# A two-layer cross-attention and feed-forward kernel: order of the quantisation's roundings, sign passes, own integers and first queries

## The diff under test

Four things are reordered or shared out anew; no arithmetic of the result changes.

1. VectorE rounds the sigmoid of chunk c+1 before it forms the product of chunk c. A wait of VectorE for its own reciprocal (`inv_ready`, 1) is dropped.
2. Of the first chunk's gate integers VectorE rounds 768 columns instead of 640, and ScalarE the other 256 instead of 384.
3. ScalarE takes the two sign passes between its three small factors, which wait for each other, instead of after them.
4. Of the three own chunks VectorE rounds two and ScalarE one, where it was one and two; and the queries of the first four heads are copied out as 1 and 3 heads, where it was 2 and 2. `max_scores` waits accordingly.

```diff
--- before.py
+++ after.py
@@ -173,7 +173,7 @@
         WFT_BANKS = (0, 1, 4)
         XQ_BANKS = (6, 5)
         NSQ_BANKS = (1, 2, 4)
-        Q_PARTS = ((1, 0, HH // 2), (2, HH // 2, HH // 2), (3, HH, HH))
+        Q_PARTS = ((1, 0, 1), (2, 1, HH - 1), (3, HH, HH))
         SCORE_BANKS = ((0, 1, 2), (0, 1, 6))
         ROW_BANKS = (6, 5)
         OUT_BANKS = (3, 2)
@@ -190,7 +190,7 @@
 
             return u == 1 and t < NB - 1
 
-        PQ_CUT = 5 * P
+        PQ_CUT = 6 * P
 
         def cols(h):
             return slice(h * HALF, (h + 1) * HALF)
@@ -479,8 +479,9 @@
 
             def max_scores(hd):
 
-                if hd in (0, HH // 2, HH):
-                    pe.wait_ge(q_hi_ready, 2 * hd // HH + 1)
+                for k in range(3):
+                    if hd == Q_PARTS[k][1]:
+                        pe.wait_ge(q_hi_ready, k + 1)
                 if hd >= 2:
                     pe.wait_ge(max_ready, hd - 1)
                 if hd == HH + 1:
@@ -779,18 +780,17 @@
                 t = slice(PQ_CUT if c == 0 else 0, T)
                 af(pq[:, c, t], act3[:, c, t], ACT.Copy, scale=qs[:, 3, 1:2]).then_inc(pq_act, 1)
             factor(qs[:, 3, 3:4], qs[:, 1, 3:4], qs[:, 3, 1:2])
+            af(sgn[:, :, :], g_raw[:, :, 0:P], ACT.Sign).then_inc(sgn_g_ready, 1)
             act.wait_ge(factor_ready, 4)
             factor(qs[:, 4, 3:4], qs[:, 3, 3:4], qs[:, 2, 3:4])
+            af(sgn_u[:, :, :], ps[:, 0:3, 0:P], ACT.Sign).then_inc(u_own_ready, 1)
             act.wait_ge(factor_ready, 5)
             factor(amax[:, 4, FC0:FC0 + 1], qs[:, 4, 3:4], SCALE_MIN * QMAX * SIG_STEPS)
-            af(sgn[:, :, :], g_raw[:, :, 0:P], ACT.Sign).then_inc(sgn_g_ready, 1)
-            af(sgn_u[:, :, :], ps[:, 0:3, 0:P], ACT.Sign).then_inc(u_own_ready, 1)
             nc.scalar.preload_act_table(ACT.Sqrt)
 
             act.wait_ge(inv_ready, 4)
-            for c in range(1, FC0):
-                af(o_own[:, c, :], act3[:, c, 0:P], ACT.Identity, scale=qs[:, 4, 1:2], bias=plus_magic[:, 0:1]
-                   ).then_inc(own_act, 1)
+            af(o_own[:, FC0 - 1, :], act3[:, FC0 - 1, 0:P], ACT.Identity, scale=qs[:, 4, 1:2], bias=plus_magic[:, 0:1]
+               ).then_inc(own_act, 1)
 
             def own_deviation(k):
                 act.wait_ge(var_ready, 5 + k)
@@ -1042,7 +1042,6 @@
             raw_maximum(NT)
             global_max(1).then_inc(inv_ready, 1)
             sx, sg = qs[:, 0, 0:1], qs[:, 1, 2:3]
-            dve.wait_ge(inv_ready, 1)
 
             def sigmoid_steps(c):
                 dve.wait_ge(sig_ready, c + 1)
@@ -1058,11 +1057,13 @@
                 raw_maximum(j)
             dve.wait_ge(raw_max, 2 * NT)
             join_max(2, NT)
-            n = sigmoid_steps(0)
+            first = sigmoid_steps(0)
             global_max(2).then_inc(inv_ready, 1)
-            product(0, n)
-            product(1, sigmoid_steps(1))
-            product(2, sigmoid_steps(2))
+            second = sigmoid_steps(1)
+            product(0, first)
+            third = sigmoid_steps(2)
+            product(1, second)
+            product(2, third)
             dve.wait_ge(p_ready, FC0)
             dve.wait_ge(factor_ready, 3)
             join_max(3, FC0)
@@ -1096,13 +1097,14 @@
             dve.wait_ge(inv_ready, 4)
             so = qs[:, 4, 2:3]
 
-            to_integers(o_own[:, 0, :], act3[:, 0, 0:P], 4, MAGIC).then_inc(own_ready, 1)
+            for c in range(FC0 - 1):
+                to_integers(o_own[:, c, :], act3[:, c, 0:P], 4, MAGIC).then_inc(own_ready, 1)
             dve.wait_ge(dve_done, n)
             for c in range(FC0):
-                if c == 0:
-                    dve.wait_ge(own_ready, 1)
+                if c < FC0 - 1:
+                    dve.wait_ge(own_ready, c + 1)
                 else:
-                    dve.wait_ge(own_act, c)
+                    dve.wait_ge(own_act, 1)
                 v.scalar_tensor_tensor(out=o_own[:, c, :], in0=o_own[:, c, :], scalar=MAGIC, in1=sgn[:, c, :],
                                        op0=ALU.subtract, op1=ALU.mult).then_inc(o_ready, 1)
             link(v.tensor_scalar(so, qs[:, 4, 0:1], qs[:, 4, 4:5], None, ALU.mult))
```

## The program it belongs to

```python
def act_qdq(x):                       # qmax = 32767
    scale = maximum(max(abs(x)) / qmax, 1e-12)
    return clip(round(x / scale), -qmax - 1.0, qmax) * scale

def L0_ffn(x, w_gate, w_up, w_down):  # x: 8 x 128 x 128, inner width 384
    x = act_qdq(x)
    up = act_qdq(x @ lpbq_dequant(w_up).T)
    gate = act_qdq(x @ lpbq_dequant(w_gate).T)
    sig = fixed_qdq_u16(sigmoid(gate))         # steps of 1/65536
    gate = act_qdq(gate * sig)
    o = act_qdq(gate * up)
    return o @ lpbq_dequant(w_down).T

def L1_xattn(x, context, Wq, Wk, Wv, Wout, bout):  # 8 heads of 128
    qh, kh, vh = heads(x @ Wq), heads(context @ Wk), heads(context @ Wv)
    sim = einsum('hid,hjd->hij', qh, kh) * SCALE   # then scaled about its mean
    return heads_joined(softmax(sim) @ vh) @ Wout + bout

x = x + L0_xattn(layernorm(x), ...)
x = x + L0_ffn(layernorm(x), ...)
x = x + L1_xattn(layernorm(x), ...)
x = x + L1_moe(layernorm(x), ...)
```

## The kernel as it stood

| what | value |
|---|---|
| time, median of 3 runs | 111.89 us (111.83 to 112.29) |
| the profiled execution: its own time | 111.84 us |
| its span on the slowest core | 110.0 us (cores: 109.5 to 110.0) |
| busy: PE, DVE, ACT, POOL | 92%, 74%, 64%, 20% |
| chain that ended last, shares by engine | PE 46%, DVE 31%, DMA 6%, ACT 5%, issue 5%, POOL 3% |

### Its profile

One profiled execution on the slowest core, in us unless ns is written; L12 is line 12 of the kernel. 1 busy time (PEld: TensorE's weight loads), 2 busy tenths in 40 slices (PEclk: granted clock), 3 DMA queues, 4 the chain that ended last, 5 costly groups with the idle time before them and its releaser, 6 DMA issues.

```text
span 110.0 us, 1884 instructions; the slowest of 8 cores (109.5 to 110.0 us)
## 1 busy us (share of the span) xinstructions
PE 101.4 (92%) x678; PEld 86.9 (79%) x678; DVE 81.2 (74%) x225; ACT 69.9 (64%) x146; POOL 22.2 (20%) x36
## 2 busy tenths in 40 slices
PE   5988999978999997999899999999999997999990
PEld 5984679878778997989687667777787795999990
DVE  5894987898999999898429849958766774584341
ACT  5005699586887999896147299684464916775740
POOL 7070009803598600000116100000000000200000
PEclk9999999999999999999999999999999999999999
DMA  2999999999700000000000000000000000000000
GB/s 64 249 258 331 297 328 336 313 328 341 277 19 6 3 0 0 0 0 6 0 0 0 3 0 0 0 0 6 0 0 0 0 0 0 0 6 0 0 0 24
DMA packets 1704, 8.78 MB, mean 80 GB/s; under 512 B 192, under 2 KB 576, under 8 KB 1312
## 3 DMA queue, kind: packets, MB, share of 16 engines
q1 hardware_dynamic: 1552, 8.61, 25.1%
q10 hardware_dynamic: 144, 0.07, 0.3%
HBM read 8.61 MB, written 0.07 MB: 79 GB/s over the span
## 4 chain that ended last, share of the span: by engine, by line
PE 46%; DVE 31%; DMA 6%; ACT 5%; issue 5%; POOL 3%; SPq 1%; DVEq 0%; ACTq 0%
DVE amax L1034 7%; PE ps L617 7%; PE ps L625 7%; DMA ctxT<-ctxT_dram 6%; DVE max_cols L1122 4%; PE ps L524 3%; PE ps L525 3%; PE ps L526 3%; PE ps L533 3%; POOL xs L271 3%; PE ps L534 3%; PE ps L535 3%; DVE act L1055 2%; PE ps L316 2%; DVE act L1082 2%
## 5 line engine op out<-in xcount | busy, mean ns | idle before, releaser
L316 PE MATMUL ps<-ones 128*128 128x128 f32 x220 | 28.8, 290 | 1.3 <-POOL minus_half L243 1.3
L316 PEld LDWEIGHTS ps<-ones 128*128 128x128 f32 x220 | 27.9, 207 | 1.4 <-POOL minus_half L243 1.3
L839 ACT ACTIVATE E<-ps 128x512 f32<-128x512 f32 x16 | 9.7, 604 | 7.3 <-PE ps L526 6.6
L1131 DVE TENSOR_TENSOR P_lo<-E,P_hi 128x512 fp32r<-128x512 f32 x16 | 10.9, 690 | 4.1 <-ACT P_hi L841 3.9
L855 ACT ACTIVATE hid<-ps,small 128x128 f32<-128x128 f32 x32 | 9.1, 368 | 4.5 <-PE ps L617 4.5
L1122 DVE TENSOR_REDUCE max_cols<-ps 128x1 fp32r<-128x1024 f32 x8 | 9.4, 1218 | 2.8 <-PE ps L490 2.8
L617 PE MATMUL ps<-x4T,w 128*128 128x128 f32 x64 | 8.6, 278 | 0.4 <-DVE x4T L1181 0.4
L625 PE MATMUL ps<-w,hid 128*128 128x128 f32 x64 | 8.3, 275 | 0.0
L617 PEld LDWEIGHTS ps<-x4T,w 128*128 128x128 f32 x64 | 7.8, 192 | 0.6 <-DVE x4T L1181 0.6
L1034 DVE TENSOR_REDUCE amax<-ps 128x1 f32<-128x512 f32 x12 | 7.9, 687 | 0.0
L625 PEld LDWEIGHTS ps<-w,hid 128*128 128x128 f32 x64 | 7.7, 192 | 0.0
(11 more groups left out here) (211 smaller groups left out, 218.5 us busy)
## 6 DMA issues: line engine op xcount, KB each, us to landing
w<-w_dram SPq DMA_DIRECT2D x2, 2048.0 KB, 22.7
watt<-watt_dram SPq DMA_DIRECT2D x1, 1792.0 KB, 14.0
wf<-wf_dram SPq DMA_DIRECT2D x1, 576.0 KB, 8.6
xs<-x_dram SPq DMA_DIRECT2D x2, 256.0 KB, 3.8
b<-b_dram SPq DMA_DIRECT2D x1, 512.0 KB, 25.4
ctxT<-ctxT_dram SPq DMA_DIRECT2D x1, 384.0 KB, 6.5
ctx<-ctx_dram SPq DMA_DIRECT2D x1, 384.0 KB, 14.7
small<-small_dram SPq DMA_DIRECT2D x1, 88.0 KB, 14.2
```

The lines of the kernel that those rows point to most:

```text
L316: mm(ps[:, bank, 0:P], ones[:, :], ones[:, :], start=True, stop=True)
L839: i = af(E[:, t, :], o, ACT.Exp, scale=SM_SCALE)
L1131: v.tensor_tensor(P_lo[:, t, :], E[:, t, :], P_hi[:, t, :].bitcast(fp32), ALU.subtract).then_inc(lo_dve, 1)
```

## Expected

The prediction took a serial chain of VectorE's roundings and products, a global maximum through TensorE and a reciprocal as the bound. Gains of 0.4 + 0.03 + 0.1 = 0.53 us gave 111.36 us, range 110.95 to 111.85 us.

## Timing with the edit

New time over old: 0.9908, so faster.

The changed kernel takes 111.06 us (median of 10 runs, 110.81 to 111.27), the kernel before, on the same chip, 112.21 us (median of 10 runs). The ratio is 0.9908 with a 95% interval of 0.9892 to 0.9924: faster by 0.92%, about 1.03 us. One of the ten runs of the kernel before was a slow one of 121.5 us, which the ratio leaves out; without it that kernel's median is 112.12 us. The forecast was a gain of 0.53 us.

A forecast was written before the change was run, and what follows sets the result against it.

The forecast's parts named there:

- Roundings one chunk ahead: VectorE's sigmoid roundings and gate products: two products each lose a wait and gain overlap, about 0.2 us each, 0.4 us.
- ScalarE's room: ScalarE's magnitudes of the up product end at 44.52 us, just before the next rounding would start at 44.63 us.
- First head alone: Query copy before the first scores: 0.12 us gap goes, but copying three heads delays later scores; 0.1 us gained.
- Columns: First chunk's gate rounding: ScalarE's share shortens by roughly 0.1 us, VectorE's longer share takes most back; 0.03 us gained.
- Own integers: Own chunks' rounding: two on VectorE put the last sign product at about the same time; 0, give or take 0.1 us.
- Signs: ScalarE's sign passes between its small factors: they lie off the path, gain 0.
- All of it arrived: Serial chain: whatever is taken off should reach the end, since the stages behind wait for it; no separate size.

## Afterwards

### Why the kernel became faster, and where the prediction fell short

The change makes the kernel 0.92% faster (ratio 0.9908), by about 1.03 us. The main cause is that VectorE no longer waits for the end of the rounding just ahead of two of its products, which is worth 0.48 us. Cut at the same instructions, the two traces differ in four places: 0.54 us in the roundings and products of gate and sigmoid, 0.32 us between the query products and the first maximum of a head, and 0.08 us each in the rounding of the gate product and in the own integers. That is 1.02 us in all. The forecast was 0.53 us on the same places, inside a range of 110.95 to 111.85 us. Its direction was right, and its sum was half of what was measured, because the terms were too small: the first head's by 0.22 us, the roundings' by 0.14 us, the own integers' by 0.08 us and the columns' by 0.05 us. That the time of 111.06 us lies inside the range is in part the range's width: the forecast counted from 111.89 us, the median of three runs, and ten runs then gave 112.21 us.

**Roundings one chunk ahead: forecast 0.4 us, measured 0.54 us.** This is the main cause. VectorE waited for its own result before each product. In the kernel before, the second rounding and its product read (start us, us, engine, line, operation):

```profile
39.69 0.69 DVE L1049 TENSOR_SCALAR sq<-act 128x1024 uint16<-128x1024 f32 x1
...
40.52 1.23 DVE L1055 CUSTOM_DVE_ANT_0 act<-gq_abs,sq 128x1024 f32<-128x1024 int16 x1
```

With nothing to wait for, the next instruction starts before the one ahead of it has ended. The changed kernel's VectorE timeline:

```profile
38.54 0.17 DVE L977 RECIPROCAL qs<-qs 128x1 f32<-128x1 f32 x1
38.62 0.67 DVE L1048 TENSOR_SCALAR sq<-act 128x1024 uint16<-128x1024 f32 x1
...
39.21 1.22 DVE L1054 CUSTOM_DVE_ANT_0 act<-gq_abs,sq 128x1024 f32<-128x1024 int16 x1
...
40.36 0.69 DVE L1048 TENSOR_SCALAR sq<-act 128x1024 uint16<-128x1024 f32 x1
...
40.96 1.22 DVE L1054 CUSTOM_DVE_ANT_0 act<-gq_abs,sq 128x1024 f32<-128x1024 int16 x1
...
42.10 1.22 DVE L1054 CUSTOM_DVE_ANT_0 act<-gq_abs,sq 128x1024 f32<-128x1024 int16 x1
```

A rounding of 0.69 us starts at 40.36 us and its neighbour at 40.96 us, 0.60 us later. In the kernel before the same pair stood 0.83 us apart. One wait therefore costs 0.23 us: 0.14 us of idle time and 0.09 us of lost overlap. Two of them are 0.46 us. Most of the rest is that the instruction after the reciprocal also starts sooner, 0.08 us after the reciprocal's start instead of 0.12 us. The forecast had the mechanism and took 0.2 us per wait, with 0.07 us of overlap. That the waits and not the order are the cause was shown by putting only the waits back into the changed kernel, with the same instructions in the same order: the stage from the joined maximum of up to that of the gate product went from 5.98 to 6.46 us, and the ratio to the kernel before from 0.9908 to 0.9955 (0.9927 to 0.9982; median 111.67 us). With the new order as the only change the stage took 5.98 to 5.99 us and the kernel gained 0.5% (ratio 0.9948, 0.9920 to 0.9975).

The Trainium skill, VectorE: DVE Perf Modes, section "The DRAIN you can't avoid", measures for eight copies in a row that a semaphore after each takes no longer than one after the last: "the semaphore costs nothing extra here". Carried over to this kernel, the change would have gained nothing in this stage. The same section also says that a next instruction that is not held starts earlier, and the trace agrees with that (0.60 us behind a rounding of 0.69 us). This case measures 0.48 us for two waits of an instruction on the one just ahead of it, with nothing else changed. The measurement decides.

**ScalarE's room: right, by a hair.** The forecast had ScalarE's magnitudes finish just before the earlier rounding could start. They are listed up to 44.65 us and the rounding starts at 44.63 us, as does VectorE's own, which waits for the same reciprocal. TensorE's products of ones end at 43.54 us, 0.01 us after the joined maximum. Three engines now meet at this place. Whether a still shorter stretch on VectorE would gain anything with these two as they are was not tried.

**First head alone: forecast 0.1 us, measured 0.32 us.** This step failed. The prediction held the first scores back until TensorE's four query products had ended, and took something off for later scores that the copy of three heads would delay. The timelines show neither. The kernel before (start us, us, engine, line, operation; PEld is TensorE's weight loads):

```profile
55.01 0.90 PEld L475 LDWEIGHTS ps<-x3T,A 128*96 128x96 f32 x8 [0.56 <-ACT x3T L801]
55.01 1.11 PE L475 MATMUL ps<-x3T,A 128*96 128x128 f32 x8 [0.37 <-ACT x3T L801]
55.72 0.82 ACT L804 ACTIVATE qT_hi<-ps 96x256 fp32r<-96x256 f32 x2 [0.77 <-PE ps L475]
56.21 0.76 PEld L490 LDWEIGHTS ps<-ctxT_hi,qT_hi 96*128 96x128 f32 x4 [0.31 <-issue]
56.24 1.16 PE L490 MATMUL ps<-ctxT_hi,qT_hi 96*128 96x512 f32 x4
```

The changed kernel:

```profile
54.44 0.90 PEld L475 LDWEIGHTS ps<-x3T,A 128*96 128x96 f32 x8 [0.56 <-ACT x3T L801]
54.44 1.11 PE L475 MATMUL ps<-x3T,A 128*96 128x128 f32 x8 [0.37 <-ACT x3T L801]
54.94 0.27 ACT L804 ACTIVATE qT_hi<-ps 96x128 fp32r<-96x128 f32 x1 [0.55 <-PE ps L475]
55.32 0.30 PEld L491 LDWEIGHTS ps<-ctxT_hi,qT_hi 96*128 96x128 f32 x2
55.35 1.51 PE L491 MATMUL ps<-ctxT_hi,qT_hi 96*128 96x512 f32 x4
55.59 0.49 ACT L804 ACTIVATE qT_hi<-ps 96x384 fp32r<-96x384 f32 x1 [0.38 <-PE ps L475]
...
56.17 5.75 DVE L1124 TENSOR_REDUCE max_cols<-ps 128x1 fp32r<-128x1024 f32 x5 [2.48 <-PE ps L491]
```

ScalarE's first copy starts 0.50 us after the first query product (0.71 us before) and takes 0.27 us for one head (0.38 us for two). The first scores start 0.91 us after the first query product instead of 1.23 us (55.01 to 56.24 us in the kernel before). That is the whole 0.32 us. In the kernel before, the first scores waited for the copy: they start 0.14 us after its end (56.10 to 56.24 us), and TensorE's weight loads stood idle for 0.30 us ahead of them (55.91 to 56.21 us). In the changed kernel they again start 0.14 us after the end of the copy (55.21 to 55.35 us), while the query products are still listed as busy until 55.55 us. The gap of 0.12 us between the listed end of the query products and the first scores, which the forecast took for what could go, was therefore no bound on the gain: the listed ends of products are modelled, and the next product enters before them. The weight loads of the query products now last until 55.34 us and those of the scores start at 55.32 us, so that TensorE is about as late as the copy; whether a still earlier copy would gain anything was not tried. The later scores had slack: the scores of the first two heads are done at 56.86 us, and VectorE, at 1.15 us for a maximum, wants the second head's at 57.32 us. Five maxima follow each other without a gap (5.75 us). With this part as the only change the kernel gained 0.3% (ratio 0.9971, 0.9952 to 0.9990), and from the first query product to the first maximum it took 1.71 to 1.73 us instead of 2.05 us.

**Columns: forecast 0.03 us, measured 0.08 us.** ScalarE's share of the first chunk stood on the chain with 0.62 us. The forecast let VectorE's longer share (0.62 us instead of 0.55 us) take most of the gain back. But VectorE had been waiting for ScalarE there, and after the change its next product starts 0.13 us after the small factor ahead of it (45.16 to 45.29 us) instead of 0.27 us (45.50 to 45.77 us). With only the columns, the signs and the own integers changed, the step from the rounding of the gate product to the first product with up took the same 0.66 us instead of 0.74 us.

**Own integers: forecast 0, give or take 0.1 us, measured 0.08 us.** From the own rounding to the residual after the down product the time fell from 1.87 to 1.79 us, and to the same 1.79 us with only the columns, the signs and the own integers changed. Before, the third sign product waited for ScalarE's second rounding, which ended at 51.54 us: the three took 0.81 us from first start to last end.

```profile
51.05 0.81 DVE L1106 SCALAR_TENSOR_TENSOR o_own<-o_own,sgn 128x128 f32<-128x128 f32 x3
```

Now they take 0.69 us, one behind the other:

```profile
50.18 0.48 DVE L981 TENSOR_SCALAR o_own<-act,qs 128x128 f32<-128x128 f32 x2
50.18 0.49 ACT L792 ACTIVATE o_own<-act,plus_magic,qs 128x128 f32<-128x128 f32 x1 [0.40 <-DVE qs L977]
50.58 0.69 DVE L1108 SCALAR_TENSOR_TENSOR o_own<-o_own,sgn 128x128 f32<-128x128 f32 x3
```

The second rounding on VectorE did not push the sign products back: they start 0.40 us after the roundings, 0.39 us before. The rounding that was added fills the time in which VectorE had waited for the end of its only one.

**Signs: forecast 0, measured 0.** With the two sign passes put back behind the factors no stage changed, and the time was 110.88 us in one run. ScalarE's table load then ends at 50.08 us, and the pass behind it starts at 50.20 us. The Trainium skill, ScalarE: Activation LUTs, section "What ACT_TABLE_LOAD costs", gives about 1283 ns for the load and, with about 1380 ns of what it calls DRAIN, about 2.66 us for a switch. The trace agrees with the load (1.28 us), not with the sum: the load starts 0.02 us after the end of the pass ahead of it, from the load's start to the next pass it shows 1.40 us, and that pass also had to wait for VectorE's reciprocal, which ends at 50.17 us.

**All of it arrived.** Nothing behind the maxima changed (44.06 and 44.05 us from the first exponential to the last residual), as the prediction assumed.

### What to carry to other kernels

When an engine's instruction waits for the one just ahead of it, look for independent work to put in between: here each such wait on VectorE cost 0.23 to 0.24 us, more than the idle time that the timeline shows, because the overlap is lost as well. Take the price of a wait from pairs of the same kernel, the distance of two starts with a wait and without one, and not from the gap alone. And hand the first consumer the smallest piece that lets it start: copying one head's queries first instead of two started everything behind them 0.32 us earlier, since the later pieces had slack.

When a chain of waits changes its engine after a change, compare the ends of the two candidates before calling the new engine the limit: here they lay 0.01 us apart.

### What the runs showed of the hardware

- Two VectorE instructions of 0.69 and 1.22 us start 0.60 us apart when nothing is waited for, and 0.82 to 0.83 us apart when the second waits for the first, whether or not it reads the first one's result.
- In the changed kernel TensorE's first score product starts 0.20 us ahead of the listed end of the query products in front of it (55.35 and 55.55 us): the listed ends of products are no bound on what follows.
- With the two sign passes behind the factors, a table load of ScalarE took 1.28 us, and the next pass, which also waited for a reciprocal of VectorE, started 1.40 us after the load's start.
